# Per-head queries and keys stacked by TensorE matmuls instead of through DRAM, in a four-stage transformer kernel

### What does this kernel compute?

```python
# second attention (hd = 8, H = 16), per batch of 512 tokens
q, k = (rope(q), rope(k))
scores = jnp.einsum('bqhd,bkhd->bhqk', q, k) / math.sqrt(hd)
scores = jnp.where(causal, scores, -1e9)
probs = jax.nn.softmax(scores, axis=-1)
attn = jnp.einsum('bhqk,bkhd->bqhd', probs, v).reshape(Bb, Tt, d) @ Wproj
x = x + attn
# third attention: the same without rope, with bias bo on the output
```

### Which lines change?

A head's 8 query rows and 8 key rows are now kept as two float32r parts (a rounded high part and the rest). Each head gets a strip of 32 partitions, four heads side by side in 128 partitions: three blocks of 8 rows and two rows for the maximum's parts. ScalarE rounds, VectorE subtracts, and TensorE places the rows of four heads into a work bank by two matmuls with 0/1 matrices (`pick`); ScalarE copies the bank into `strips`, and writes ones into the keys' two rows by a bias. Eight such stacks are made for a batch. The DRAM tensors and their transfers are gone. Score matmuls read 32 partitions of float32r in place of 108 (scores) or 72 (maxima) of bfloat16. In a tile that holds two heads a semaphore orders the second head's matmul after the first one's. The maxima are split into two parts, added to the query strip by TensorE, and copied by ScalarE. In all attentions two reductions of a tile with two blocks of one head (384 and 128 columns) become one over 4 x 128.

```diff
-STACK = PIECES * PIECES * HD_S
-SHIFT_ROW = 96
+STRIP = P // GROUP
+SHIFT_ROW = 3 * HD_S
+STACK_STEP = {"sq0": 17, "sk0": 18, "sq1": 21, "sk1": 23, "sq2": 31, "sk2": 33, "sq3": 40, "sk3": 41}
+SECOND_STACK_STEP = {"sq0": 30, "sk0": 31, "sq1": 32, "sk1": 33, "sq2": 36, "sk2": 37, "sq3": 41, "sk3": 42}
...
-                    for place in range(home.shape[1]):
-                        sp.dma_start(home[:, place], piece[:, w, place % PIECES, :]).then_inc(s.spilt.sem, 16)
...
-                    sp.dma_start(QS[rows, heads, :], q_pieces[heads].rearrange("h g d t -> (g d) h t")
...
+            sp.wait_ge(A2.scores.sem, A2.scores.at(0, ST_TILES))
             for dst, src in ((bo[:, :], c_bo.to_broadcast([P, C])), (Wg[:, :], w_gate), (W1[:, :, :], w1.rearrange("e d f -> d e f")),
...
+            nc.gpsimd.memset(MS32[:, :, :].bitcast(F32), 0.0).then_inc(zeroed, 1)
             nc.gpsimd.memset(VS[:, :, :, :], 0.0).then_inc(zeroed, 1)
...
+            def turn_small_max(s, b, name, g, k):
+                pe.wait_ge(s.pieces.sem, s.pieces.at(b, k))
+                s.work.wait_free(pe, b, name)
+                bank = work[s.work.bank(name)]
+                pe.matmul(bank[:, :], identr[:, :], strips[:, 2 * g, :], start=True, stop=False)
+                for i in range(TILES):
+                    last = pe.matmul(bank[:, i * P:(i + 1) * P], MS32[:, i, :], identr[:, :], start=False,
+                                     stop=i == TILES - 1)
+                last.then_inc(s.work.ready.sem, 1)
+
+            def stack(s, b, name, operand_ready):
+                w, g = "qk".index(name[1]), int(name[2])
+                if g == 0:
+                    operand_ready(s, b, w)
+                s.work.wait_free(pe, b, name)
+                bank, rows = work[s.work.bank(name)], slice(STRIP * g, STRIP * (g + 1))
+                pe.matmul(bank[:, :], pick[rows, 2 * w, :], parts[rows, 2 * w, :], start=True, stop=False)
+                pe.matmul(bank[:, :], pick[rows, 2 * w + 1, :], parts[rows, 2 * w + 1, :], start=False, stop=True
+                          ).then_inc(s.work.ready.sem, 1)
...
+            def strip(w, h, c0, c1):
+                return strips[STRIP * (h % GROUP):STRIP * (h % GROUP + 1), 2 * (h // GROUP) + w, c0:c1]
+
+            def small_scores(s, b, n, beside):
...
+                bank, blocks = st[n % ST_BANKS], small_tile(n)
+                two_heads = blocks[0][0] != blocks[-1][0]
+                for k, (h, j, c, w) in enumerate(blocks):
+                    if two_heads and k == 1:
+                        beside()
+                        pe.wait_ge(s.half.sem, s.half.at(b, n // PAIR_TILES + 1))
+                    last = pe.matmul(bank[:, c:c + w], strip(1, h, j * P, (j + 1) * P), strip(0, h, j * P, j * P + w),
+                                     start=True, stop=True)
+                    if two_heads and k == 0:
+                        last.then_inc(s.half.sem, 1)
+                last.then_inc(s.scores.sem, 1)
+                if not two_heads:
+                    beside()
...
+            def small_max(s, b, name, m, nth):
+                bank = work[s.work.bank(name)]
+                if two_heads_in(m):
+                    max_mask(s, m, bank, 0)
+                    pe.wait_ge(s.max_half.sem, s.max_half.at(b, nth + 1))
+                    max_block(s, m, bank, 1)
+                    last = max_mask(s, m, bank, 1)
+                else:
+                    s.work.wait_free(pe, b, name)
+                    blocks = range(len(max_tile(m)))
+                    for k in blocks:
+                        max_block(s, m, bank, k)
+                    for k in blocks:
+                        last = max_mask(s, m, bank, k)
+                last.then_inc(s.work.ready.sem, 1)
...
-                    rows = src[SHIFT_ROW:SHIFTED, 0:T].rearrange("p (o t) -> p o t", o=1)
-                    last = v.tensor_copy(QS[SHIFT_ROW:SHIFTED, GROUP * g:GROUP * g + GROUP, :],
-                                         rows.to_broadcast([SHIFTED - SHIFT_ROW, GROUP, T]))
...
+            def turned(s, b, name, g):
+                copy(s, b, name, strips[:, 2 * g, :])
...
+                elif i == 2:
+                    last = v.tensor_reduce(to[:, 0:4], src[:, :].rearrange("p (k c) -> p k c", c=P), AX_X,
+                                           ALU.max, negate=True)
...
-                step(v.tensor_tensor(rot[:, 0, :], qk, piece[:, w, 0, :], ALU.subtract))
-                step(v.tensor_copy(piece[:, w, 1, :], rot[:, 0, :]))
-                v.tensor_tensor(piece[:, w, 2, :], rot[:, 0, :], piece[:, w, 1, :], ALU.subtract
-                                ).then_inc(s.split.sem, 1)
...
+                dve.wait_ge(s.rounded.sem, s.rounded.at(b, w + 1))
+                return v.tensor_tensor(parts[:, 2 * w + 1, :], src, parts[:, 2 * w, :].bitcast(F32), ALU.subtract)
```

More of the change, by code:

```diff
@@ L313, in at @@
         names = ["hT"] * (n == SMALL_TURN_STEP)
-        return names + [x for x, later in products.items() if n == OPERAND_STEP + later]
+        names += [x for x, later in products.items() if n == OPERAND_STEP + later]
+        return names + [x for x in STACKS if STACK_STEP[x] == n]
     return at
@@ L585, in _ @@
                 sp.dma_start(dst, src).then_inc(loaded_fold, 16)
-            for dst, src in ((identf[:, :], ident_d), (order[:, :, :], order_d)):
+            for dst, src in ((identf[:, :], ident_d), (order[:, :, :], order_d), (ones_rows[:, :], ones_d)):
                 sp.dma_start(dst, src).then_inc(loaded_const, 16)
@@ L633, in _ @@
                 sp.dma_start(dst, src).then_inc(loaded_rot, 16)
[L634 to L650, removed]
+            sp.wait_ge(A2.scores.sem, A2.scores.at(0, PAIR_TILES))
+            sp.dma_start(pickF[:, :, :], pick_d.rearrange("p (k c) -> p k c", c=P)).then_inc(loaded_rot, 16)
+            sp.wait_ge(A2.scores.sem, A2.scores.at(0, ST_TILES))
             for dst, src in ((bo[:, :], c_bo.to_broadcast([P, C])), (Wg[:, :], w_gate), (W1[:, :, :], w1.rearrange("e d f -> d e f")),
@@ L655, in _ @@
                 sp.dma_start(dst, src).then_inc(loaded_moe, 16)
[L656 to L667, removed]
+            sp.wait_ge(C2.scores.sem, C2.scores.at(0, 1))
             for dst, src in ((WfI[:, 0:HID], f_gate), (WfI[:, HID:2 * HID], f_up),
@@ L800, in scores @@
                 bank = st[n % ST_BANKS]
-                for h, j, c, w in tile(n):
+                for h, j, c, w in pair_tile(n):
                     q0 = j * P
[L803 to L809, removed]
-                        last = pe.matmul(bank[:, c:c + w], selb[:, h % GROUP, :], MT[:, g % 2, q0:q0 + w],
-                                         start=False, stop=True)
@@ L813, in scores @@
-                last.then_inc(s.scores.sem, 1)
+                    for k, (q, key) in enumerate(passes):
+                        pe.matmul(bank[:, c:c + w], key(h, q0, q0 + P), q(h, q0, q0 + w), start=k == 0, stop=False)
+                    pe.matmul(bank[:, c:c + P], identb[:, :], maskTb[:, :], start=False, stop=False)
+                    last = pe.matmul(bank[:, c:c + w], selb[:, h % GROUP, :], MT[:, g % 2, q0:q0 + w],
+                                     start=False, stop=True)
+                last.then_inc(s.scores.sem, 1)
@@ new lines, in max_block, with max_mask, two_heads_in @@
+            def max_block(s, m, bank, k):
+                h, i, c, w = max_tile(m)[k]
+                return pe.matmul(bank[:, c:c + w], strip(0, h, i * P, (i + 1) * P), strip(1, h, 0, w), start=k == 0, stop=False)
+            def max_mask(s, m, bank, k):
+                _, _, c, w = max_tile(m)[k]
+                return pe.matmul(bank[:, c + w - P:c + w], identb[:, :], maskb[:, :], start=False,
+                                 stop=k == len(max_tile(m)) - 1)
+            def two_heads_in(m):
+                blocks = max_tile(m)
+                return blocks[0][0] != blocks[-1][0]
@@ L872, in first_maxima, with first_small_maxima @@
                 s.work.wait_copied(pe, 0, "turn0")
+            def first_small_maxima(s):
+                for m in range(AHEAD):
+                    small_max_begun(s, 0, f"max{m}", m)
+                    small_max(s, 0, f"max{m}", m, m // PAIR_TILES)
+                turn_small_max(s, 0, "turn0", 0, 1)
+                s.work.wait_copied(pe, 0, "turn0")
             def attention(s, b, passes, of_maxima, high, low, per_bank, own, following, next_maxima):
@@ L927, in small_output @@
                 turn_y(s, b, GROUPS - 1)
-                copied(s, b, [f"y{g}" for g in range(GROUPS)])
+                copied(s, b, [f"y{g}" for g in range(GROUPS)], "yT")
                 s.work.wait_free(pe, b, "yT")
@@ L1040, in small_values, with small_attention @@
                 last.then_inc(s.work.ready.sem, 1)
-            def stacked(s, b, groups):
-                for g in groups:
-                    pe.wait_ge(s.stack[g].sem, s.stack[g].at(b, s.stack[g].per))
```

(110 more changed lines are left out.)

213 lines of the change are left out of this document (95 added, 118 removed).

### Where does the old version spend its time?

How to read it: one execution, slowest core, us unless ns; L and a number is a source line. 1 busy time by engine, 2 the same in 40 slices (tenths; PEclk the granted TensorE clock), 3 DMA queues, 4 the chain that set the end, 5 groups by cost and what they waited for, 6 DMA issues and landing times.

```text
span 1359.7 us, 24469 instructions
## 1 busy us (share of the span) xinstructions
PE 1233.1 (91%) x7856; PEld 818.1 (60%) x7856; DVE 883.2 (65%) x2093; ACT 657.5 (48%) x1132; POOL 364.3 (27%) x525
## 2 busy tenths in 40 slices
PE   6899989999998988788788988999999898989987
PEld 3577767777776866534343444888888544444434
DVE  4768777785777689586868683233333687877733
ACT  3366646665664646134343446544543244444442
POOL 2144424434442645022222222000000022222210
PEclk9799999999999989689898998999999699999999
DMA  4000000000000004512121200000002221313001
GB/s 125 1 1 2 1 0 0 0 0 0 0 0 3 14 12 106 140 51 51 39 61 37 63 1 1 1 1 0 0 0 56 46 67 36 83 29 97 10 1 31
DMA packets 51979, 39.69 MB, mean 29 GB/s; under 512 B 13220, under 2 KB 49488, under 8 KB 51920
## 3 DMA queue, kind: packets, MB, share of 16 engines
q1 hardware_dynamic: 51136, 38.66, 10.9%
q0 software_dynamic: 784, 0.28, 0.2%
HBM read 28.78 MB, written 9.44 MB: 28 GB/s over the span
## 4 chain that ended last, share of the span: by engine, by line
PE 70%; DVE 14%; issue 8%; SPq 2%; DMA 2%; ACT 2%; DVEq 1%; POOL 0%; POOLq 0%; ACTq 0%
PE values L846 9%; PE scores L808 8%; PE values L832 8%; PE values L1107 7%; PE work L772 7%; PE work L780 7%; PE scores L804 5%; DVE MX L1539 3%; PE work L781 3%; PE scores L811 2%; PE work L1119 2%; PE work L1121 2%; PE work L1120 2%; PE work L948 2%; PE scores L809 1%
## 5 line engine op out<-in xcount | busy, mean ns | idle before, releaser
L1539 DVE TENSOR_REDUCE MX<-work 128x1 f32<-128x512 f32 (+2 forms) x576 | 269.3, 504 | 109.3 <-PE work L781 106.0
L1287 ACT ACTIVATE PS<-scores 128x512 f32<-128x512 f32 x320 | 185.6, 599 | 224.8 <-PE scores L804 224.2
L704 POOL TENSOR_TENSOR PL<-full,PH 128x512 fp32r<-128x512 f32 x160 | 207.2, 1295 | 308.9 <-ACT PH L1263 308.3
L715 POOL TENSOR_SCALAR_AFFINE_SELECT PS<-PS 128x256 f32<-128x256 f32 (+1 forms) x320 | 118.4, 374 | 432.5 <-ACT PS L1287 432.0
L846 PE MATMUL values<-PS,VS 128*32 128x512 f32 (+3 forms) x1024 | 182.4, 462 | 1.6 <-POOL PS L715 1.4
L1262 ACT ACTIVATE full<-scores 128x512 f32<-128x512 f32 x160 | 95.6, 597 | 152.8 <-PE scores L811 150.9
L780 PE MATMUL work<-KS,QS 72*128 72x512 bf16 (+3 forms) x512 | 146.2, 327 | 22.3 <-DVE MX L1539 12.2
L781 PE MATMUL work<-maskb,identb 128*128 128x128 bf16 x768 | 162.9, 236 | 0.0
L804 PE MATMUL scores<-QS,KS 108*128 108x512 bf16 (+3 forms) x512 | 129.3, 317 | 6.1 <-ACT VS L1268 4.3
L1850 DVE SCALAR_TENSOR_TENSOR latent<-values,ge,latent 128x128 f32<-128x128 f32 x128 | 36.1, 344 | 132.6 <-PE values L1107 132.6
L1585 DVE RECIPROCAL sums<-sums 128x128 f32<-128x128 f32 x128 | 120.8, 944 | 0.0
(11 more groups left out here) (186 smaller groups left out, 2408.8 us busy)
## 6 DMA issues: line engine op xcount, KB each, us to landing
QS<-q_pieces SPq DMA_DIRECT2D x96, 96.0 KB
KS<-k_pieces SPq DMA_DIRECT2D x96, 96.0 KB
k_pieces<-piece SPq DMA_DIRECT2D x40, 128.0 KB, 2.4
q_pieces<-piece SPq DMA_DIRECT2D x24, 128.0 KB, 2.4
W<-in_w SPq DMA_DIRECT2D x1, 2048.0 KB
out<-X SPq DMA_DIRECT2D x4, 256.0 KB, 2.3
X<-in_x SPq DMA_DIRECT2D x1, 768.0 KB, 7.9
small<-in_w_small SPq DMA_DIRECT2D x1, 640.0 KB, 5.7
```

What stands on the lines that cost most here:

```text
L704: nc.gpsimd.tensor_tensor(PL[:, n % P_RING, :], full[:, n % FULL_RING, :], PH[:, n % P_RING, :].bitcast(F32), ALU.subtract).then_inc(s.low ...
L715: nc.gpsimd.affine_select(blocks, blocks, [[0, blocks.shape[1]], [1, P]], ALU.is_ge, nought, base=0, channel_multiplier=-1).then_inc(s.cau ...
L1287: nc.scalar.activation(PS[:, n % PS_RING, :], st[n % ST_BANKS][:, :], ACT.Exp, scale=HD_S ** -0.5).then_inc(s.probs.sem, 1)
L1539: last = v.tensor_reduce(MX[:, g % 2, i, h % GROUP:h % GROUP + 1], src[:, c:c + w], AX_X, ALU.max, negate=True)
```

### How long did it take before?

| what | before |
|---|---|
| median time of three runs | 1361.25 us |
| the profiled execution's own time | 1362.44 us |
| its span in the profile | 1359.7 us |
| TensorE (PE) busy | 1233.1 us, 91% |
| VectorE (DVE) busy | 883.2 us, 65% |
| ScalarE (ACT) busy | 657.5 us, 48% |
| GpSimd (POOL) busy | 364.3 us, 27% |
| chain that ended last | PE 70%, DVE 14%, issue 8%, DMA 2%, ACT 2% |
| DMA | 39.69 MB in 51979 packets |

### What happened to the run time?

Change in run time: +12.5%.

The kernel became slower: 1527.43 us (median of four runs, 1518.81 to 1536.92) against 1358.84 us for the kernel before; the ratio is 1.125, with a 95% interval of 1.120 to 1.130. The profiled execution took 1518.81 us with a span of 1517.1 us.

The account below looks back on a forecast made before the run. TensorE's order of work, held up by work banks VectorE had not emptied, sets B's and C's pace. Batch savings (B 7 us, C 4) total 44, plus 8 from waits and reductions, less 6 for A's stacks and experts: net 46, 1315 us, range 1278 to 1347.

Parts of the forecast that it names:

- each tile's score hides behind its maxima: Score and maxima matmuls of B and C: overlapping row strips save up to 0.2 us on 40 tiles, 8 us; counted 5.
- the likeness to the value matmuls: Basis for expecting overlap: four value matmuls of 512 columns in different column strips ran in 1.05 us together.
- a float32r score matmul costs what a bfloat16 one does: Score matmuls of B and C: the prediction's sum holds no term for the float32r type.
- The lighter VectorE work: Batches of B and C: 10 us of DVE work removed per batch, returning 6 us in B and 3 in C.
- The stack matmuls: Added TensorE work per batch: sixteen pick matmuls and four of 512 columns, about 0.26 us each; 5 us, or 3.5 well pipelined.
- The DMA wait of 4.3 us before B's first maxima: Start of B: this wait goes; with a little at C's start and A's merged reductions, 8 us.
- The way to slower that was named: B and C: strips do not overlap, bank stalls of 0.5 us at 24 places a batch; 1417 us; slower overall 0.07.

### Why was the prediction wrong?

The prediction was 1315 us, 46 us faster, with 7% for slower. The kernel took 1527 us.

**The main cause, which the forecast did not have: TensorE's clock.** It worked every term out at full clock; the batches of the second and third attention (B and C) ran at 0.90 to 1.00 before. With the scores in strips of 32 partitions the granted clock was 0.93 and 0.91 in B's first two batches, but 0.83 in its third, 0.82 to 0.83 in the first three of C, and 0.58 and 0.55 in the last of each, although TensorE was busy for about 95% of the time or more. In C's last batch it stayed at 1.2 GHz for some 90 us, the first 60 of them without a gap. With these matmuls put back on all 128 partitions and nothing else changed but a scale factor, the clock was 0.95 to 1.00 in all these batches and the kernel took 1414 us, 113 us less of the 169 us that it was slower than before. Counted from the clock, as span times one less the mean clock, the loss is 62 us before, 178 us after and 32 us in that kernel. Strips alone put into the kernel before cost 68 us, 1426 us against 1358. Which property of a strip matmul it is that keeps the clock low stays open: a strip reads fewer partitions, and two strips also run at the same time and change with whole-array matmuls, and these were not separated. With denser whole-array work put in at the end of each batch the mean clock stayed low (0.886); it then rose sooner behind the seam and fell again inside the batch.

**"If matmuls in different 32-partition row strips overlap as well, each tile's score hides behind its maxima ... I count 5."** They do overlap, and the gain was sized about right: at full clock a score and a maxima matmul of 512 columns together took 0.43 us in strips and 0.58 us one after the other in the same type on 128 partitions. But it was paid back. In bfloat16, before, the two took 0.45 us one after the other, so float32r took away almost all of the gain (with the strips stored as bfloat16 the pair took 0.32 us). Behind the pair the mask, which uses the whole array, took 0.16 us in place of 0.06, and a tile with two heads, where the second block waits for the first, 1.07 us in place of 0.57 (0.74 in float32r on 128 partitions). The step that failed is the likeness to the value matmuls: four of those run together in 1.05 us, all of one shape, with nothing of another shape in between.

**That a float32r score matmul costs what a bfloat16 one does.** The forecast priced nothing for the type. With all 128 partitions in both, float32r took 1414 us and bfloat16 1366 us: 48 us, or about 0.05 us on each of the 1024 score and maxima matmuls of B and C. In strips the type cost 92 us (1435 us with bfloat16 strips, one run).

**The lighter VectorE work, "about half of it should come back as time".** The work went away as counted, about 10 us a batch and 86 us in all. With neither strips nor float32r the rest of the change gave 1366 us, 9 us slower than before: a batch of B took 68.4 us as before (68.5), one of C 62.7 us against 59.8. TensorE's waits for VectorE before the maxima and the turning of their parts fell only from 39 to 28 us over the whole kernel, and its own work grew. The stack matmuls were sized at 5 us a batch, or 3.5; a pair of them took 0.65 us from start to the next matmul, so eight pairs and four products for the maxima are about 6.5 us a batch. The price had been taken from a group of bfloat16 matmuls of several widths. Gain and added work cancelled at best: these batches of B ran at a clock of 1.00 against 0.93 to 0.95 before, and took as long.

**The DMA wait of 4.3 us before B's first maxima** went, as forecast, and was followed three tiles later by a wait of 4.26 us for VectorE (1.28 us before).

**The way to slower that was named**, with stalls at 24 places a batch and 1417 us, assumed that strips do not overlap and that banks stall TensorE. The 0.5 us by which a tile with two heads grew (0.57 to 1.07 us) equals its price, but by luck: 0.33 of it is strips against 128 partitions and 0.17 the type, and none a wait for a bank. It did not have the clock, and was 110 us short.

### What carries over to other kernels?

Where TensorE sets the pace, ask of a new matmul form what it does to the granted clock, not only to the number of matmuls: an engine 97% busy in narrow strips was slower than the same work on the whole array. Overlapping strips saved 0.12 to 0.15 us a pair of 512 columns here; a whole-array mask behind every pair, two heads in one bank and the weight loads of a 4-byte type ate that. Whether strips pay where many of the same shape follow one another was not tried. Work moved from an engine with a third of its time free to the one that is the bottleneck has to buy back more waiting than it adds, so size it by start-to-start distances in a timeline.

### What did the runs show of the hardware?

In the changed kernel TensorE stayed at 1.2 GHz for about 90 us, and its matmuls followed one another without a gap for the first 60. With the longer work at the seams it fell from 2.4 GHz in the middle of such a stretch (0.60 in a window with 4.00 of 4.00 us busy). The same program on 128 partitions had a mean clock of 0.977. The Trainium skill's "TensorE: Matmul & The Clock Gate", in its part on the clock gate, says that the clock depends on how busy the engine has been; in this case's traces the busy share alone does not tell it: 0.83 at 97% busy in strips, 1.00 at 96% busy on 128 partitions (a batch of C in each).

Two matmuls in different strips of 32 partitions, writing different banks, started within 10 ns of each other and ended together. From the start of the pair to the next matmul were 0.32 us in bfloat16 and 0.43 us in float32r. One after the other on 128 partitions, two matmuls of 512 columns took 0.44 us in bfloat16 and 0.58 us in float32r, of which the second, whose weight load began while the first ran, took 0.24 us.
